# A four-layer graph network in float32: layers two to four in one unrolled schedule, padded weights for the logits, softmax in two halves, and a shorter list of operations in the tridiagonal step

**Trace summary.** One profiled execution on the slowest core, in us unless ns is written; L12 is line 12 of the kernel. 1 busy time (PEld: TensorE's weight loads), 2 busy tenths in 40 slices (PEclk: granted clock), 3 DMA queues, 4 the chain that ended last, 5 costly groups with the idle time before them and its releaser, 6 DMA issues.

```text
span 1287.4 us, 19190 instructions
## 1 busy us (share of the span) xinstructions
PE 1027.8 (80%) x4529; PEld 758.4 (59%) x4529; DVE 929.3 (72%) x4341; ACT 662.7 (51%) x2099; POOL 237.5 (18%) x793
## 2 busy tenths in 40 slices
PE   5888777777779566830397998698999999999996
PEld 3666666666665223620265997477864444667885
DVE  6888787777779999999688554567645435555776
ACT  3555555555549796500253543012779555555655
POOL 5444444444440100000000000000000000000296
PEclk9999999999999898855598999799999999999998
DMA  5000000000000000000000000000000000000013
GB/s 158 1 2 1 2 2 1 1 2 1 2 1 1 1 1 0 1 1 31 35 1 0 1 0 1 1 0 1 1 1 0 1 0 1 1 1 1 1 42 90
DMA packets 11663, 12.37 MB, mean 10 GB/s; under 512 B 688, under 2 KB 9136, under 8 KB 11312
## 3 DMA queue, kind: packets, MB, share of 16 engines
q1 hardware_dynamic: 11568, 11.37, 3.0%
HBM read 7.17 MB, written 4.19 MB: 9 GB/s over the span
## 4 chain that ended last, share of the span: by engine, by line
PE 49%; DVE 32%; ACT 13%; issue 5%; DVEq 1%; POOL 0%; ACTq 0%; POOLq 0%
PE bank L1842 12%; PE bank L1850 8%; PE bank L1509 7%; DVE whh_sb L545 6%; DVE sg L781 3%; ACT colw L1240 3%; ACT sm L1243 3%; DVE sg L784 2%; PE bank L1742 2%; DVE RT L545 2%; PE bank L1708 2%; PE bank L1753 2%; ACT VR L1234 2%; ACT OT L1452 2%; PE bank L1719 2%
## 5 line engine op out<-in xcount | busy, mean ns | idle before, releaser
L1509 PE MATMUL bank<-RT 128*128 128x128 f32 (+62 forms) x504 | 173.0, 441 | 83.9 <-DVE RT L545 72.1
L1509 PEld LDWEIGHTS bank<-RT 128*128 128x128 f32 x504 | 126.4, 312 | 133.1 <-DVE RT L545 131.0
L1842 PE MATMUL bank<-H,wih_sb 128*128 128x256 f32 (+2 forms) x624 | 203.0, 474 | 2.1 <-ACT OT L1452 2.1
L1452 ACT ACTIVATE OT<-bank,bsum 128x256 f32<-128x256 f32 (+2 forms) x312 | 150.5, 565 | 92.9 <-PE bank L1850 77.6
L1842 PEld LDWEIGHTS bank<-H,wih_sb 128*128 128x128 f32 x624 | 117.4, 190 | 79.2 <-issue 48.9
L483 POOL TENSOR_TENSOR lnt<-stx 128x16 f32<-128x16 f32 x3 | 1.0, 336 | 681.9 <-DVE stx L1156 681.9
L1850 PE MATMUL bank<-OT,whh_sb 128*128 128x256 f32 (+2 forms) x384 | 113.8, 439 | 3.7 <-DVE OT L1145 3.7
L545 DVE SCALAR_TENSOR_TENSOR whh_sb<-sg,noff,wih_sb 128x15 f32<-128x15 f32 x504 | 95.1, 230 | 0.4
L1850 PEld LDWEIGHTS bank<-OT,whh_sb 128*128 128x128 f32 x384 | 72.0, 190 | 39.1 <-issue 13.6
L1509 PE MATMUL bank<-RT,buf 128*128 128x127 f32 (+62 forms) x252 | 84.5, 433 | 0.9 <-DVE buf L545 0.4
L1245 ACT ACTIVATE colw<-buf,mt 128x1 f32<-128x1 f32 x126 | 37.2, 295 | 81.3 <-POOL mt L424 81.3
(11 more groups left out here) (476 smaller groups left out, 2453.0 us busy)
## 6 DMA issues: line engine op xcount, KB each, us to landing
out<-X SPq DMA_DIRECT2D x16, 256.0 KB, 2.6
wih_sb<-wih SPq DMA_DIRECT2D x1, 1024.0 KB, 4.8
whh_sb<-whh SPq DMA_DIRECT2D x1, 1024.0 KB, 7.0
mat<-mats SPq DMA_DIRECT2D x1, 704.0 KB, 5.6
adj_sb<-adj SPq DMA_DIRECT2D x1, 64.0 KB, 1.9
adjT_sb<-adj_t SPq DMA_DIRECT2D x1, 64.0 KB, 1.9
X<-x SPq DMA_DIRECT2D x4, 0.5 KB, 10.4
col<-cols SPq DMA_DIRECT2D x1, 23.0 KB, 2.1
```

The source lines that it names most:

```text
L1452: ins = a.activation(cut(to, w), cut(gate_bank(w, h, j), w), GATE_FN[j], bias=bsum[:, 4 * (w - 1) + j:4 * (w - 1) + j + 1])
L1509: return t.matmul(dst, column.to_broadcast([N, N]), sel, start=True, stop=True)
L1842: ins = t.matmul(cut(gate_bank(w, h, j), w), wih_sb[:, w - 1, j * D:(j + 1) * D], x_in, start=(w < SKIPS or i == 0 or j in (0, 2)), stop=( ...
```

**Timings so far.**

- profiled execution: 1289.2 us, its span 1287.4 us
- granted clock, mean: 0.938 of full speed
- busy: TensorE 1027.8 us (80%), VectorE 929.3 us (72%), ScalarE 662.7 us (51%), GpSimd 237.5 us (18%)
- tridiagonal loop: first TensorE instruction at 11.1 us, last spread at 381.4 us
- one step of it: writes of the next column started at 250.06, 252.92 and 255.78 us
- LSTM, first matmul: 956.8 us

**Task.**

```python
# layer one: batchnorm twice
agg = einsum('nm,bmd->bnd', A_hat, x); h = relu(bn(agg @ W1.T + b1)); x = layernorm(x + bn(h @ W2.T + b2))
# layer two: eigenvectors U of the normalised Laplacian (128 x 128, found on the chip)
_, U = eigh(L_norm)
h = relu(einsum('mn,bnd->bmd', U.T, x) @ W1 + b1); x = layernorm(x + einsum('nm,bmd->bnd', U, h @ W2 + b2))
# layer three: attention over 256 edges, 4 heads of 32
Xq, Xv = x @ W_lin.T, x @ W_val.T
e = einsum('behd,hd->beh', leaky_relu(Xq[:, src] + Xq[:, dst], 0.2), a) + log(adj[src, dst] + 1e-8)
attn = softmax of e over the edges of one src
Y = segment_sum(attn * Xv[:, dst], src); x = layernorm(x + Y @ W_out.T)
# layer four: two graph convolutions, then LSTMs over windows of 1, 2, 3 and 4 nodes
h = relu(adj @ (x @ Wg0 + bg0)); h = relu(adj @ (h @ Wg1 + bg1))
for p in 1..4: h[:, p-1::p] = last state of an LSTM over the windows of p nodes
x = layernorm(x + h)
```

**Modification.** Layers two to four up to the LSTMs become one unrolled schedule of 69 steps t. Layer two starts at step 0, the two parts of layer three at 16 and 32, the convolutions at 48, so the draining stages of one phase and the first stages of the next are issued in the same steps; banks and buffers are dealt out anew for that. The normalisation ahead of layer two moves from VectorE to ScalarE and works in place, and TensorE reads `x` itself, so ScalarE's copy of each group (`feed_group`) goes in all three phases that had one. The statistics are finished in three sets, with the square root a step ahead of its use. The logits of 32 graphs are accumulated in one bank: a block of 128 weight columns, zero but for 4, is the stationary side and the edge sums of 256 columns the moving one, where the edge sums were stationary and the 4 weight columns moved. They come out with edges along the free axis, so their copies out of PSUM and the transposes ahead of the softmax go. The softmax is worked in two halves of 32 graphs, in four parts each, one part per step (steps 28 to 31 and 36 to 39).

In the tridiagonal step ScalarE no longer forms the squared length of the reflection vector (two dependent operations, `V1SQ` and `DEN`); it copies the first element on its own, and VectorE forms the signed norm and the length from it. The mask `sgn` and one multiplication behind the reciprocal (`MK`) go; the product with the matrix column is formed ahead of the reciprocal's use. VectorE has twelve operations up to the next column where it had ten.

```diff
-EARLY = slice(0, B * 3 // 4)
-LATE = slice(B * 3 // 4, B)
+SETS = [slice(0, B // 2), slice(B // 2, B * 3 // 4), slice(B * 3 // 4, B)]
+L1, L2A, L2B, L3A = 0, G, 2 * G, 3 * G
+END = 4 * G + 5
+HALF = G // 2
...
-def steps(eng, step, lag):
-
-
-    head = lag + 2 + lag % 2
-    for s in range(head):
-        step(s, s % 2)
-    with eng.Fori(head, G - 1, 2) as s:
-        step(s, 0)
-        step(s + 1, 1)
-    for s in range(G, G + lag):
-        step(s, s % 2)
-
-
...
+        attn = OT[:, 10 * E:12 * E].rearrange("p (c e) -> p c e", c=2)
+        qs = [OT[:, 12 * E + h * GW:12 * E + (h + 1) * GW] for h in range(2)]
+        wide2 = [OT[:, 16 * E + h * 2 * GW:16 * E + (h + 1) * 2 * GW] for h in range(2)]
+        apad = edge_idx
...
@@ GpSimd, tridiagonal step @@
                 pool.wait_ge(s_sum, k + 1)
+                if k < N - 3:
+                    gp.tensor_scalar(cw(FB), cw(SIG), TINY, below4[:, k + 2:k + 3], ALU.is_le, ALU.mult
+                                     ).then_inc(s_bs, 1)
                 gp.tensor_scalar(dead2[:, k:k + 1], cw(SIG), TINY, 2.0, ALU.is_le, ALU.mult).then_inc(s_flag, 1)
-                pool.wait_ge(s_flag, k + 1)
-                gp.tensor_scalar(cw(BS), dead2[:, k:k + 1], -1.0, below2[:, k + 2:k + 3], ALU.add, ALU.mult
-                                 ).then_inc(s_bs, 1)
                 pool.wait_ge(s_s, k + 1)
                 pool.wait_ge(s_a, k + 1)
                 gp.tensor_scalar(cw(SA1), A[:, k + 1:k + 2], snorm[:, k:k + 1], None, ALU.mult).then_inc(s_sa1, 1)
+                pool.wait_ge(s_flag, k + 1)
                 pool.wait_ge(s_rec, k + 1)
                 gp.tensor_scalar(mt[:, k:k + 1], dead2[:, k:k + 1], -2.0, sc(TAU), ALU.add, ALU.mult).then_inc(s_mt, 1)
...
@@ VectorE, tridiagonal step @@
-                x1, s, g = row[:, k + 1:k + 2], snorm[:, k:k + 1], sgn[:, k:k + 1]
-
-                dve.wait_ge(s_vrow, k + 1)
-                need(did(v.tensor_scalar(g, x1, 0.0, 0.5, ALU.is_ge, ALU.subtract)))
+                v1, s = row[:, k + 1:k + 2], snorm[:, k:k + 1]
+
                 dve.wait_ge(s_r, k + 1)
-                v.tensor_tensor(s, sc(TWOS), g, ALU.mult).then_inc(s_s, 1)
+                dve.wait_ge(s_x1, k + 1)
+                w2 = did(v.scalar_tensor_tensor(out=cw(W2S), in0=cw(X1), scalar=0.0, in1=sc(TWOS),
+                                                op0=ALU.is_ge, op1=ALU.mult))
+                xm = did(axpy(cw(XMS), sc(TWOS), -0.5, cw(X1)))
+                need(w2)
+                axpy(s, sc(TWOS), -0.5, cw(W2S)).then_inc(s_s, 1)
+                need(xm)
+                v.tensor_tensor(v1, cw(XMS), cw(W2S), ALU.add).then_inc(s_vr1, 1)
                 dve.wait_ge(s_s, k + 1)
                 axpy(V[:, k:k + 1], unit_cols[:, k + 1:k + 2], s, XC).then_inc(s_v, 1)
-                v.tensor_tensor(x1, x1, s, ALU.add).then_inc(s_vr1, 1)
-                dve.wait_ge(s_den, k + 1)
-                v.reciprocal(sm[:, IR2:IR2 + 2], sm[:, TWOS:TWOS + 2]).then_inc(s_rec, 1)
                 dve.wait_ge(s_vr1, k + 1)
+                dve.wait_ge(s_sum, k + 1)
+                den = did(axpy(sc(DEN), v1, v1, cw(SIG)))
+                dve.wait_ge(s_vrow, k + 1)
                 dve.wait_ge(s_yr, k + 1)
                 n1 = did(dot(sc(N1), bank[0][:, J], row[:, J], scr[:, J]))
-                dve.wait_ge(s_rec, k + 1)
+                need(den)
+                v.reciprocal(sm[:, IR2:IR2 + 2], sm[:, TWOS:TWOS + 2]).then_inc(s_rec, 1)
                 if k < N - 3:
+                    dve.wait_ge(s_yc, k + 1)
                     dve.wait_ge(s_bs, k + 1)
-                    mk = did(v.tensor_tensor(sc(MK), cw(BS), sc(IR2), ALU.mult))
+                    yb = did(v.scalar_tensor_tensor(out=sc(YB), in0=cw(FB), scalar=below2[:, k + 2:k + 3],
+                                                    in1=bank[2][:, 0:1], op0=ALU.subtract, op1=ALU.mult))
                     need(n1)
+                    dve.wait_ge(s_rec, k + 1)
                     kap = did(v.scalar_tensor_tensor(out=sc(KAP), in0=sc(N1), scalar=sc(TAU), in1=sc(IR2),
                                                      op0=ALU.mult, op1=ALU.mult))
-                    need(mk)
-                    dve.wait_ge(s_yc, k + 1)
-                    need(did(axpy(sc(YN), bank[2][:, 0:1], sc(MK), delta[:, k + 2:k + 3])))
+                    need(yb)
+                    need(did(axpy(sc(YN), sc(YB), sc(IR2), delta[:, k + 2:k + 3])))
                     need(kap)
                     dve.wait_ge(s_xt, k + 1)
                     axpy(XC, cw(XT4), sc(KAP), sc(YN)).then_inc(s_xc, 1)
...
@@ VectorE, layers two to four @@
+            def norm_sets(t, first):
+
+                for k, at_ in enumerate((HALF, G * 3 // 4, G)):
+                    if t == first + at_:
+                        need(n[0])
+                        finish_norm(SETS[k])
+                    if t == first + at_ + 1:
+                        finish_root(SETS[k])
...
+            def softmax(part, k):
+
+                if part == 0:
+                    dve.wait_ge(s_ln, 1)
+                    dve.wait_ge(g2["logit"], (k + 1) * HALF)
+                    v.tensor_tensor(le[:, k, :], bank[1][:, 0:E], log_adj[:, :], ALU.add).then_inc(x2["read"], 1)
+                    dve.wait_ge(x2["read"], k + 1)
+                    did(v.tensor_tensor_scan(scf[:, k, :], far_f[:, :], le[:, k, :], -FAR, ALU.add, ALU.max))
+                    link(v.tensor_tensor_scan(scb[:, k, ::-1], far_b[:, ::-1], le[:, k, ::-1], -FAR, ALU.add, ALU.max))
+                    link(v.tensor_tensor(scf[:, k, :], scf[:, k, :], scb[:, k, :], ALU.max))
+                    v.tensor_tensor(le[:, k, :], le[:, k, :], scf[:, k, :], ALU.subtract).then_inc(x2["exp_in"], 1)
+                if part == 1:
+                    dve.wait_ge(x2["exp"], k + 1)
+                    did(v.tensor_tensor_scan(scf[:, k, :], same_f[:, :], pr[:, k, :], 0.0, ALU.mult, ALU.add))
+                    link(v.tensor_tensor_scan(scb[:, k, ::-1], same_b[:, ::-1], pr[:, k, ::-1], 0.0, ALU.mult, ALU.add))
+                    link(v.tensor_tensor(scf[:, k, :], scf[:, k, :], scb[:, k, :], ALU.add))
+                    did(v.tensor_tensor(scf[:, k, :], scf[:, k, :], pr[:, k, :], ALU.subtract))
+                if part == 2:
+                    need(n[0])
+                    link(v.reciprocal(scb[:, k, :], scf[:, k, :]))
+                    v.tensor_tensor(pr[:, k, :], pr[:, k, :], scb[:, k, :], ALU.mult).then_inc(x2["attn"], 1)
+                if part == 3:
+                    dve.wait_ge(x2["turned"], k + 1)
+                    v.tensor_copy(attn[:, :, k * N:(k + 1) * N],
+                                  bank[2 if k == 0 else 0][:, 0:E].rearrange("p (c n) -> p c n", c=2)
+                                  ).then_inc(x2["copied"], 1)
...
+            for t in range(END):
+                norm_sets(t, L1 + 4)
+                if t - L1 - 3 in range(G):
+                    g = t - L1 - 3
                     dve.wait_ge(f1["val"], g + 1)
-                    if since(g, 2):
+                    if g >= 2:
                         dve.wait_ge(f1["res"], g - 1)
-                    v.tensor_tensor(buf[2][q][:, :].rearrange("p (b d) -> p b d", d=D),
-                                    bank[4][:, :].rearrange("p (b d) -> p b d", d=D),
-                                    b2b[:, :].unsqueeze(1).to_broadcast([N, TPG, D]),
-                                    ALU.add).then_inc(f1["val_copied"], 1)
-                if on(s, 5):
-                    add_and_stats(s - 5, bank[6 + (par - 5) % 2][:, :], f1["res"], f1["added"])
-            steps(dve, step, 5)
-
-
-            def step(s, par):
-                if on(s, 0) and not at(s, 0):
-                    normalise(s, g2["normed"])
-                if at(s, 1):
-                    link(v.memset(sg[:, 95:96], 0.0))
-                    finish_norm(LATE)
-                if on(s, 2):
-                    g = s - 2
-                    q = par % 2
+                    with_row(buf[2][g % 2][:, :], bank[2][:, :], b2b).then_inc(f1["val_copied"], 1)
+                if t - L1 - 4 in range(G):
+                    add_and_stats(t - L1 - 4, bank[3][:, :], f1["res"], f1["added"])
...
+                for k in range(2):
+                    softmax(t - (L2A + 4 + HALF * (k + 1)), k)
...
@@ ScalarE, tridiagonal step @@
-                a.activation(VR[k % 2][:, k + 1:N], bank[1][:, k + 1:N], ACT.Copy).then_inc(s_vrow, 1)
                 a.activation(sc(TWOS), bank[1][:, N:N + 1], ACT.Sqrt, scale=4.0).then_inc(s_r, 1)
-                a.activation(cw(ABS1), bank[1][:, k + 1:k + 2], ACT.Abs).then_inc(s_den0, 1)
+                a.activation(cw(X1), bank[1][:, k + 1:k + 2], ACT.Copy).then_inc(s_x1, 1)
+                a.activation(VR[k % 2][:, k + 2:N], bank[1][:, k + 2:N], ACT.Copy).then_inc(s_vrow, 1)
                 a.activation(WB[:, k + 2:N], bank[1][:, k + 2:N], ACT.Square, accum_out=cw(SIG)).then_inc(s_sum, 1)
```

(240 more changed lines are left out.)

279 lines of the change are left out of this document (120 added, 159 removed).

**Outcome.** Faster: a run takes 1.8% less time than it did.

The kernel after takes 1266.61 us (median of four runs, 1265.36 to 1266.9) against 1289.26 us before: a ratio of 0.9821, 95% interval 0.9804 to 0.9838, or 22.7 us less. The forecast was 1231 us, between 1212 and 1252 us: the direction was right, the size was less than half.

The account below looks back on a forecast made before the run. TensorE was taken to set the pace from the eigenvectors to the LSTMs, the reciprocal's wait to cost time in the tridiagonal step. 1289 - 35 (overlap) - 23 (tridiagonal) = 1231 us, between 1212 and 1252 us.

Parts of the forecast that it names:

- 35 of them in layers two to four: Eigenvectors to LSTMs: overlapping phases saves about 35 us of the 52 us by which 325.6 us exceeds TensorE's 273 us.
- 23 in the tridiagonal loop: Tridiagonal loop: 0.18 us saved of each 2.86 us step, times 126, gives 23 us.
- the 60 us: Layer two: sixteen groups at the old pace of 3.77 us per group need 60 us of TensorE's 273 us.
- filling, draining and crowded steps: Layers up to the LSTMs: 12 us remain for first fill and last drain, 5 us for crowded VectorE steps.
- 0.18 us per step: Tridiagonal step: the part of ScalarE's 1.1 us taken as collectable, out of 2.86 us per step.
- the reciprocal would start 0.2 us sooner: Tridiagonal step: with VectorE forming the reflection vector's length, the reciprocal can start some 0.2 us sooner.
- The wait that the prediction saw: Tridiagonal step: the reciprocal waits for the reflection vector's length, which ScalarE starts at 253.90 and delivers at 255.00.
- two more operations in the step: Tridiagonal step: two more VectorE operations lie in it, one reason to expect only 0.18 us.
- the next limit: Tridiagonal step: TensorE's matrix-column product ends only at 255.00 with two dependent operations behind, so most of 1.1 us stays.
- The logits: Logits: nothing saved; per group 4 matmuls of 256 columns replace 8 of 4 columns.
- The 0.25 us: Logits: each old matmul instruction of 4 columns took 0.25 us all the same.
- The other side: Merged schedule: in-order queues make each of 69 steps 1 us longer, about 1300 us; chance of slower 0.03.

**Why the prediction was right in its direction and wrong in its size.**

The kernel went from 1289.3 to 1266.6 us, 22.7 us less; 58 us had been forecast, 35 of them in layers two to four and 23 in the tridiagonal loop.

**The main cause of what was gained** is the overlap across phase borders. From layer two's first graph matmul to the first LSTM matmul the kernel before needed 325.6 us, of which TensorE was busy for 292.1 us; after, it is 309.1 us with 288.6 us busy. TensorE's waits of 0.5 us and more where one phase ends and the next begins, the softmax included, came to 29.7 us before and 7.5 us after, 22.3 us less; layer two's own waits behind its first group rose from 2.5 to 11.9 us. The largest single hole before was the softmax: TensorE waited 13.5 us for VectorE ahead of the transposes at 814.06 us, and it then ran at half the clock (granted 0.54 from 814 to 824 us): the first four matmuls of 512 columns behind them took 3.62 us. Before:

```profile
814.06 1.12 PE L1512 MATMUL bank<-identw,OT 128*128 128x128 f32 x4 [13.46 <-DVE OT L1066]
814.97 3.62 PE L1742 MATMUL bank<-H,dst_hot 128*128 128x512 f32 x4
```

After:

```profile
788.78 1.88 PE L1694 MATMUL bank<-H,dst_hot 128*128 128x512 f32 x4
```

After the change matmuls of layer three's first part run while the first half of the softmax is worked on, TensorE is busy for all of 785 to 800 us at a granted clock of 1.00, and the same four matmuls take 1.88 us. The Trainium skill, "TensorE: Matmul & The Clock Gate", Part 1, gives two levels, 1.2 and 2.4 GHz, the lower after idleness and the higher after activity. The trace agrees: 3.62 against 1.88 us is close to two to one. The kernel before with the tridiagonal part of the change alone took 1282.1 us, so everything but that part is worth 15.5 us; that the overlap is what brings it is read from these waits, as no kernel with the overlap alone was run.

**The main cause of what was missing in the layers** is the change's own move of the normalisation ahead of layer two to ScalarE. The step of the prediction that failed is the 60 us that it put down for layer two's sixteen groups: it took layer two's old pace of 3.77 us per group for the new schedule and overlooked that ScalarE's queue now held the normalisation behind the relu. In the new schedule the relu of one group, four activations for another and the two matmuls that lead from those to the next relu form a ring of 4.33 us, where TensorE's own work is 3.50 us. Moving the four activations ahead of ScalarE's two copies, with no work added or taken away, brought the kernel to 1249.4 us, and moving them to VectorE to 1249.2 us: 17 us that the prediction had counted as saved. In the traces the stretch is 19.0 us shorter with the block ahead on ScalarE: 11.05 us of it are waits of TensorE, and 7.95 us are busy time for the same matmuls, with a mean granted clock of 0.99 instead of 0.97. With the block moved ahead on ScalarE, the stretch up to the LSTMs is 290.1 us (625.2 to 915.3 us), and the forecast for it was 325.6 - 35 = 290.6 us. So the forecast's total for the layers held once the ring was gone. That it fits to 0.5 us is in part luck: layer two then ran at 3.50 us per group, 4 us less over sixteen groups than the 60 us of the sum, so what the sum gave to filling, draining and crowded steps, 17 us, was some 4 us too little; and the 290.1 us are of the fastest of four executions, 1.7 us below their median.

The ring isn't a matter of ScalarE's load. Its work per group there is 0.60 us of copy, 0.69 us of relu and 1.64 us of normalisation, 2.9 us in 3.5 us. But four activations of 128 columns with scale and bias from memory are dear beside one of 512: each takes 0.482 us, and the copy of a whole group took 0.62 us. The Trainium skill, "ScalarE: Activation LUTs", What ACT_TABLE_LOAD costs, puts an activation at 186 ns and 0.833 ns per column, with some 93 ns for each operand read through a pointer and as much of overlap between neighbours. By that rule the estimate is 479 ns for one and 1.64 us for four; the trace agrees, at 482 ns and 1.64 us.

**The main cause of what was missing in the tridiagonal loop** is that VectorE's train of small operations took the place of ScalarE's chain and is nearly as long. The forecast was 0.18 us per step, since the reciprocal would start 0.2 us sooner; measured were 0.058 us per step (365.33 to 358.12 us over 124 intervals). That step failed: counted from the write of the column, the reciprocal starts at 253.20 - 251.11 = 2.09 us where it started at 255.04 - 252.92 = 2.12 us before, and over the 124 steps of the loop it is on average 0.04 us later. The wait that the prediction saw was there; before, VectorE stood idle ahead of the reciprocal for ScalarE 118 times, 27.8 us together:

```profile
L703 DVE RECIPROCAL sm<-sm x126: 158/167/168, 13.2 to 381.3; 128x2 f32<-128x2 f32 x126
...
  ACT sm L1243: 27.8, 118
```

After, that wait is gone, but seven operations of VectorE stand between ScalarE's results and the reciprocal where four stood: two more for the signed norm and the length, and the dot product with the row, which stood behind the reciprocal before. What was gained lies behind the reciprocal, where three operations instead of four now stand ahead of the column's: it is 0.67 us on average from the reciprocal to the next column, before 0.77 us. The chain of waits of the kernel after shows TensorE's spread, then ScalarE's root, then VectorE alone.

```profile
251.38 0.67 PE bank L1458 x2
...
252.08 0.17 ACT sm L1210
...
252.42 0.16 DVE colw L685
...
252.65 0.12 DVE snorm L530
...
252.96 0.20 DVE sm L530
...
253.28 0.14 DVE sm L705
...
253.47 0.23 DVE sm L709
...
253.85 0.23 DVE RT L530
```

The prediction did count two more operations in the step, but gave them no price of their own. Of the 0.18 us it expected, 0.12 us didn't come; over the loop that is 7 us where 23 us were forecast. With the squared length formed a second time and never read, the kernel took 1277.1 us, 10.5 us more, or 0.089 us per step. GpSimd, whose last operation of the step starts about 0.13 us later than before (2.62 against 2.49 us behind the column, medians), was the rival: without its new flag product the kernel took 1265.9 us, as good as no change. TensorE's matrix-column product, which the prediction named as the next limit, is close behind: it doesn't stand in the chain above, but in 64 of the 124 steps VectorE's operation that reads it starts within 0.06 us of its end, and in 24 of these it starts more than 0.10 us behind the reciprocal, where 0.08 us is usual. So the trace suggests that a shorter train would soon wait for TensorE; a kernel in which VectorE doesn't wait for it wasn't tried.

**The two parts add up.** With the tridiagonal part alone the kernel took 1282.1 us, its loop within 0.3 us of that in the kernel after.

**The logits** were forecast to cost TensorE the same, and did: the eight matmuls per group of 4 columns took 1.70 us a group before, from the first start to the start behind the last, and a group of layer three's first part took 5.69 us; the four of 256 columns take 1.73 us, and a group 5.68 us. The 0.25 us that the prediction gave for each old instruction is a duration that overlaps with the next one's: sixteen such records started within those 1.70 us, so the price is 0.11 us each.

**The other side**, a time of 1300 us from a schedule whose queues hold each other in every one of its 69 steps, didn't come. The danger was real, in 16 steps and not in 69: the ring in layer two is just such a hold, of 0.83 us a step.

**What to carry to other kernels.**

When work moves to an engine that has time to spare, look at where it goes in that engine's queue and not only at the load: here the same four activations cost 17 us behind the relu and nothing ahead of it. When a schedule is rebuilt, take the pace of each stage from the new order of its queues; the old pace holds only for the old order. In a serial loop of one-column operations, moving a chain to another engine gains the difference of the two trains: count the slots on the new one, at what one more of them costs (0.089 us here), and look which other engine's result the shorter chain would meet next.

**What the runs showed of the hardware.**

A VectorE operation on one column lasts 0.15 to 0.22 us, but in a train most start before the last has ended: in one step of the kernel after at 252.42, 252.50, 252.62, 252.69, 252.81 and 252.95 us, which is 0.07 to 0.14 us apart; further on in the same step two of them start 0.19 and 0.25 us behind the one before. So durations summed up overstate such a train, and its price is read from the starts. One more operation in it, the squared length formed a second time, moved the reciprocal by 0.098 us on average and the step by 0.089 us. The slow fill of layer two cost clock too: in the kernel after TensorE waited 2.2 and 2.3 us ahead of the second and third group, and its first 15 us ran at a granted clock of 0.62; with the normalisations placed ahead the second group waited 0.8 us and the third not at all, and the clock was 0.77.
